# Values of an attention block: from four small products behind copied key columns to one transposed product, a doubled copy and four transposes

## The chip, the cores and the metric

The kernel runs on 1 core of a Trainium2 chip. The metric is the device time of one execution in microseconds (us), lower is better. The kernel before has a median of 179.54 us over 3 runs (179.24 to 180.86).

## The reference

The input is x, 4 batches of 512 tokens of width 128, all float32. Two residual layers follow one another, each around a layer norm before and one after.

The first layer is dilated segment attention with 16 heads of width 8. The tokens are put in a snake order and cut into 4 segments of 128 queries. Each query of a segment sees only every second key of its own segment, 64 keys:

```
qkv = x @ w_qkv.T                       # q, k, v: 4 x 512 x 16 x 8 each, in snake order
kd  = kh.reshape(B, H, S, SEG, hd)[:, :, :, ::2]     # 64 keys of each 128
vd  = vh.reshape(B, H, S, SEG, hd)[:, :, :, ::2]
o   = softmax(qh * hd**-0.5 @ kd^T) @ vd
x   = x + layernorm(o @ w_out.T)
```

The second layer is a mixture of experts over the same 2,048 tokens: 8 experts of width 128, the best two weighted, and a gated shared expert. It takes the second half of the time, and the change does not touch it.

## The kernel before

**Tiles.** A batch b is the unit of work. Its normalised x is transposed into one PSUM bank (x_T, L343), and split in two parts of lower precision whose sum is the float32 value: xTh (ScalarE, x_high, L737) and xTl (VectorE, x_low, L1047). Every float32 product of the projections is then three products of the fast float32r form (split3, L355): high by high, low weight by high, high by low. qkv (L360) makes the queries of all 512 tokens, transposed, in bank PBk, and the keys of every second token, transposed, in bank PA. These are split again: qch and kch by ScalarE (qk_high, L752), qcl and kcl by VectorE (qk_low, L1054). Products with selection matrices spread the heads over 4 groups of 96 rows: select_k (L371) for the keys, copied out by ScalarE (k_rows, L780), select_q (L387) for the queries, copied out by ScalarE for groups 0 to 2 and by VectorE for group 3 (q_rows, L774 and L1079). VectorE makes the blocks Kb out of the keys (k_blocks, L1061).

**Values.** The values are wanted with the key on the partition, and twice: partitions 0 to 63 and 64 to 127 hold the same 64 keys of a segment. In the kernel before, GpSimd makes the tiles xkh and xkl for that (key_columns, L268): every second column of xTh and xTl, 64 for each segment, written twice side by side. values(b) (L397) then multiplies them by the weight of the values, 3 products for each of 4 segments, 12 with 128 columns each, into PBk. ScalarE copies the result into Vb (v_blocks, L787), masked.

**Attention.** scores_q (L408) gives scores with the query on the partition, from which VectorE takes the maxima (maxima, L1086). max_split (L1093) writes them as a high and a low part into Mq, max_T (L426) transposes Mq, and both engines copy the result behind the queries (max_rows). scores_k (L434), with the key on the partition, then gives scores less their maximum. ScalarE takes the exponential (exps, L807), attend (L450) multiplies by the values, attend_T (L466) transposes back and VectorE divides (divide, L1102). output_T and project finish the layer, residual and residual2 add and normalise.

**Order.** Each engine has one queue, in the order written out by hand from L523 (TensorE), L832 (ScalarE), L1170 (VectorE) and L292 (GpSimd). Semaphores tie them together. Before the loop stand batch 0 in full up to its maxima, and batch 1 up to its key rows. Pass i of the loop (i = 0, 1, 2) does the second half of the attention of batch i, the scores and values of batch i + 1, and x_T, qkv and select_k of batch i + 2, where there is one. In a pass TensorE has values(i + 1) after the second of four score tiles, and qkv(i + 2) after the third; ScalarE has normalise_x(i + 3), v_blocks(i + 1) and x_high(i + 2) one after the other, and qk_high(i + 2) after its last exponentials. After the loop comes the mixture of experts, in which the second half of batch 3's attention is threaded.

**GpSimd's queue** holds few things: the powers (a reciprocal square root by a power, powers, L285), key_columns, and w_low (L264): the low parts of the router's weights (rwl), of the shared expert's (gul) and, as the last thing of i = 0 and behind key_columns(2), of the 8 experts' first weights (w1l, 1,024 columns). Later it adds the weighted outputs of some experts (add_weighted, L300).

**Banks.** PA and PBk are each used in turn by qkv, select_k, select_q and, before, PBk by values and PA by x_T. Who may write is told by the waits at the head of each function.

Of the kernel before, what the change touches and what calls it, by code (L numbers as in the profile page):

```python
# [16 lines left out]
F32 = mybir.dt.float32  # L17
# [6 lines left out]
P = 128  # L24
# [65 lines left out]
def program(nc, x, w_qkvT, w_outT, router_w, w1, w2, gate_up, down, gate_w, xp, consts, out):  # L90
    with ExitStack() as ctx:
# [3 lines left out]
        def sem(name):  # L95
# [17 lines left out]
        kcl = sb("kcl", [P, KB], F32R)  # L113
        xkh = sb("xkh", [P, NT, P], F32R)
        xkl = sb("xkl", [P, NT, P], F32R)
        Qs = sb("Qs", [P, 2, G, T], F32R)
# [64 lines left out]
                 "w1hs w1ls guhs guls rwhs rwls rwz "  # L181
# [74 lines left out]
        def _(pool):  # L256
# [10 lines left out]

            def key_columns(b):  # L268

                if b >= 1:  # L270
                    pool.wait_ge(S["v_ps"], b)
                for to, src, done in ((xkh, xTh, "xh"), (xkl, xTl, "xl")):
                    pool.wait_ge(S[done], b + 1)
                    nc.gpsimd.tensor_copy(
                        to[:].rearrange("p s (two k) -> p s two k", two=2),
                        src[:, 0:T:2].rearrange("p (s k) -> p s k", s=NT).unsqueeze(2)
                        .to_broadcast([P, NT, 2, KEYS])).then_inc(S["xk"], 1)

            def router_exp(b):
# [13 lines left out]
            powers(0, 1)  # L293
            key_columns(0)
            powers(0, 2)
            key_columns(1)
            powers(0, 3)
# [10 lines left out]
            for i in range(B):  # L308
                if i >= 1:
                    powers(1, i - 1)  # L310
                if i + 2 < B:
                    key_columns(i + 2)
                if i >= 1:
                    powers(2, i - 1)
                if i == B - 1:
                    add_weighted(0)
                if i == 0:
                    w_low(w1l[:], w1n[:], w1h[:], S["w1hs"], 1, S["w1ls"])
# [16 lines left out]
        def _(pe):  # L335
# [7 lines left out]
            def x_T(b):  # L343
                if b == 0:
                    pe.wait_ge(ld_id, 16)
                if b >= 1:
                    pe.wait_ge(S["qs_a"], 3 * b)
                if b >= 3:
                    pe.wait_ge(S["yc"], b - 2)
                for t in range(NT):  # L350
                    pe.wait_ge(S["xn"], NT * b + t + 1)
                    i = tp(PA[:, t * P:(t + 1) * P], XN[:, b % 2, t], ident)
                i.then_inc(S["xT_ps"], 1)
# [6 lines left out]
            def qkv(b):  # L360
                pe.wait_ge(S["xh"], b + 1)
                pe.wait_ge(S["xl"], b + 1)
                if b == 0:
                    pe.wait_ge(S["wTh"], 1)
                    pe.wait_ge(S["wTl"], 1)
                else:
                    pe.wait_ge(S["vb"], 2 * b)
                split3(PBk[:], wqkvh[:, 0], wqkvl[:, 0], xTh[:], xTl[:]).then_inc(S["qc"], 1)
                split3(PA[:, 0:KB], wqkvh[:, 1], wqkvl[:, 1], xTh[:, 0:T:2], xTl[:, 0:T:2]).then_inc(S["kc"], 1)

            def select_k(b):  # L371
# [5 lines left out]
                for half in range(2):  # L377
                    if half == 1:
                        pe.wait_ge(S["qh"], b + 1)
                        pe.wait_ge(S["ql"], b + 1)  # L380
                    for g in (0, 1):
                        o = (PA, PBk)[half][0:MROW, g * KB:(g + 1) * KB]
                        mm(o, sel[:, 2 * half + g, 4:7], kch[:], start=True, stop=False)
# [3 lines left out]
            def select_q(b, g):  # L387
# [3 lines left out]
                else:  # L391
                    pe.wait_ge(S["qs_a"], 3 * b + g - 1)
                o = (PA, PBk)[g % 2][0:MROW, :]
                mm(o, sel[:, g, 0:3], qch[:], start=True, stop=False)
                mm(o, sel[:, g, 2:5], qcl[:], start=False, stop=True).then_inc(S["qs_ps"], 1)  # L395

            def values(b):  # L397

                pe.wait_ge(S["qs_d"], b + 1)
                pe.wait_ge(S["xk"], 2 * b + 2)  # L400
                for s in range(NT):
                    o = PBk[:, s * P:(s + 1) * P]
                    mm(o, xkh[:, s], wqkvh[:, 2], start=True, stop=False)
                    mm(o, xkh[:, s], wqkvl[:, 2], start=False, stop=False)
                    i = mm(o, xkl[:, s], wqkvh[:, 2], start=False, stop=True)
                i.then_inc(S["v_ps"], 1)
# [77 lines left out]
            def project(b):  # L484
# [3 lines left out]
                if b < B - 2:  # L488
                    pe.wait_ge(S["qs_a"], 3 * (b + 3))
                elif b < B - 1:  # L490
# [93 lines left out]
            def hidden(n, wh, wl, b):  # L584

                if b == 0:
                    if n == 0:
                        pe.wait_ge(S["vb"], 2 * B)
                        pe.wait_ge(S["qs_a"], 3 * B)
                        pe.wait_ge(S["yc"], B - 2)  # L590
# [132 lines left out]
        def _(act):  # L723
# [13 lines left out]
            def x_high(b):  # L737
                act.wait_ge(S["xT_ps"], b + 1)
                if b >= 1:
                    act.wait_ge(S["kc"], b)  # L740
                    act.wait_ge(S["xk"], 2 * b)
                A(xTh[:], PA[:], ACT.Copy).then_inc(S["xh"], 1)
# [8 lines left out]

            def qk_high(b):  # L752
                act.wait_ge(S["qc"], b + 1)
                if b >= 1:
                    act.wait_ge(S["qs_ps"], G * b)
                A(qch[:], PBk[:], ACT.Copy, scale=QSCALE).then_inc(S["qh"], 1)
                act.wait_ge(S["kc"], b + 1)
                if b >= 1:
                    act.wait_ge(S["ks_ps"], 2 * b)
                A(kch[:], PA[:, 0:KB], ACT.Copy).then_inc(S["kh"], 1)  # L760

# [12 lines left out]
            def q_rows(b, g):  # L774
                if b >= 2:
                    act.wait_ge(S["s2"], 8 * (b - 1))
                act.wait_ge(S["qs_ps"], G * b + g + 1)
                A(Qs[0:MROW, b % 2, g], (PA, PBk)[g % 2][0:MROW, :], ACT.Copy).then_inc(S["qs_a"], 1)  # L778

            def k_rows(b, half):  # L780
                act.wait_ge(S["ks_ps"], 2 * b + half + 1)
                if b >= 1:
                    act.wait_ge(S["kb_d"], HG * b)
                A(Ks[0:MROW, 2 * half:2 * half + 2], (PA, PBk)[half][0:MROW, :].rearrange(  # L784
                    "p (g n) -> p g n", g=2), ACT.Copy).then_inc(S["ks"], 1)
# [218 lines left out]
        def _(dve):  # L1004
# [42 lines left out]
            def x_low(b):  # L1047
                dve.wait_ge(S["xh"], b + 1)
                if b >= 1:
                    dve.wait_ge(S["kc"], b)  # L1050
                    dve.wait_ge(S["xk"], 2 * b)
                V.tensor_tensor(xTl[:], PA[:], xTh[:].bitcast(F32), ALU.subtract).then_inc(S["xl"], 1)

            def qk_low(b):  # L1054
                dve.wait_ge(S["qh"], b + 1)
                V.scalar_tensor_tensor(out=qcl[:], in0=PBk[:], scalar=QSCALE, in1=qch[:].bitcast(F32),  # L1056
                                       op0=ALU.mult, op1=ALU.subtract).then_inc(S["ql"], 1)
                dve.wait_ge(S["kh"], b + 1)
                V.tensor_tensor(kcl[:], PA[:, 0:KB], kch[:].bitcast(F32), ALU.subtract).then_inc(S["kl"], 1)

# [18 lines left out]
            def q_rows(b):  # L1079
# [3 lines left out]
                dve.wait_ge(S["qs_ps"], G * b + G)  # L1083
                V.tensor_copy(Qs[0:MROW, b % 2, G - 1], PBk[0:MROW, :]).then_inc(S["qs_d"], 1)

# [328 lines left out]
```

## Time and profile before

| what | number |
|---|---|
| median of 3 runs | 179.54 us (179.24 to 180.86) |
| the profiled execution's own time | 180.58 us |
| span from its first to its last instruction | 178.6 us |
| TensorE matmuls, busy | 154.3 us, 86% of the span |
| VectorE, busy | 132.1 us, 74% |
| ScalarE, busy | 112.9 us, 63% |
| GpSimd, busy | 48.6 us, 27% |
| the chain that ended last, by engine | TensorE 59%, VectorE 26%, ScalarE 5%, issue 4% |
| mean granted TensorE clock | 0.98 of full speed |

The opening (up to about 31 us) is followed by the three passes, which begin near 32, 50 and 70 us, and by the experts from about 90 us on. The profiled execution took 2.0 us more than its span, which is what lies around the program. PE in a row is TensorE, DVE is VectorE, ACT is ScalarE and POOL is GpSimd. A busy share says little about a single stage here, because the limits change from stage to stage; the chain of waits and the order in time say which engine a stage hangs on.

### The profile page before, as it was taken

Reading aid. Unit: us, or ns where it says so; the run is one execution under the profiler, and the core shown is the slowest. Engines: PE = TensorE matmul, PEld = TensorE weight load, DVE = VectorE, ACT = ScalarE, POOL = GpSimd, SP = SyncE. Lnnn points to the kernel's source line nnn. Section 1 sums busy time; section 2 is a strip of 40 time slices with the busy share of each in tenths; the row PEclk is TensorE's granted clock in tenths of the full one; section 3 lists DMA queues with packets and bytes.
Section 4 is the critical chain, followed back from the end, with each engine's and each line's share of the span. In section 5 each row is a group of like instructions: output and inputs, shape, how many; then the busy total and the mean of one; then the engine's idle time right before and its main releaser. Section 6 shows DMA issues by size and latency. Waiting matters only on the chain.

```text
span 178.6 us, 3657 instructions
## 1 busy us (share of the span) xinstructions
PE 154.3 (86%) x1204; PEld 130.6 (73%) x1204; DVE 132.1 (74%) x499; ACT 112.9 (63%) x264; POOL 48.6 (27%) x47
## 2 busy tenths in 40 slices
PE   6987777799769988699789999999999899999920
PEld 5654656698549966699478886989997899979920
DVE  1738689954784799668956885858999963996793
ACT  4366448795658647864487659954778376846803
POOL 4250224008000330002200220239743079402211
PEclk9999999999999999999969999999999999999995
DMA  5999500000000000000000000000000200020102
GB/s 169 285 290 232 90 2 4 0 2 4 0 0 0 4 0 4 0 0 6 0 2 0 4 0 0 4 0 2 4 0 0 61 4 2 0 59 4 46 13 59
DMA packets 10753, 6.03 MB, mean 34 GB/s; under 512 B 880, under 2 KB 10736, under 8 KB 10736
## 3 DMA queue, kind: packets, MB, share of 16 engines
q1 hardware_dynamic: 10064, 5.48, 13.1%
q10 hardware_dynamic: 672, 0.33, 0.6%
q8 instruction: 10, 0.16, 0.4%
q14 instruction: 7, 0.06, 0.1%
HBM read 3.71 MB, written 1.05 MB: 27 GB/s over the span
## 4 chain that ended last, share of the span: by engine, by line
PE 59%; DVE 26%; ACT 5%; issue 4%; DMA 2%; POOL 1%; POOLq 0%; ACTq 0%; DVEq 0%
PE bank L629 15%; PE bank L445 7%; PE bank L356 6%; DVE negm L1090 5%; PE bank L358 5%; PE bank L357 5%; DVE Kb L1067 5%; PE bank L422 3%; PE bank L462 3%; DVE ST L1017 3%; DMA XP<-in_x_snake 2%; PE bank L495 2%; DVE X L1238 2%; DVE qcl L1056 1%; PE bank L481 1%
## 5 line engine op out<-in xcount | busy, mean ns | idle before, releaser
L290 POOL TENSOR_TENSOR RS<-VE,nhalf 128x4 f32<-128x4 f32 x15 | 15.4, 1026 | 86.0 <-DVE VE L1022 86.0
L1238 DVE SCALAR_TENSOR_TENSOR X<-bank,CW,X 128x128 f32<-128x128 f32 x80 | 22.5, 343 | 7.8 <-PE bank L629 7.7
L1090 DVE TENSOR_REDUCE negm<-bank 128x8 f32<-128x512 f32 x32 | 20.7, 685 | 8.5 <-PE bank L422 8.5
L629 PEld LDWEIGHTS bank<-w2n,Pr 128*128 128x128 f32 x192 | 25.0, 191 | 2.0
L629 PE MATMUL bank<-w2n,Pr 128*128 128x128 f32 x192 | 25.1, 275 | 0.0
L813 ACT ACTIVATE Pr<-bank 128x512 f32<-128x512 f32 x32 | 17.9, 599 | 10.5 <-PE bank L445 10.5
L920 ACT ACTIVATE Pr<-bank 128x512 f32<-128x512 f32 x27 | 16.3, 605 | 11.9 <-PE bank L358 11.8
L445 PE MATMUL bank<-Qs,Kb 128*128 128x128 f32 x128 | 17.8, 276 | 0.1
L445 PEld LDWEIGHTS bank<-Qs,Kb 128*128 128x128 f32 x128 | 16.4, 192 | 1.2 <-issue 0.7
L356 PE MATMUL bank<-XH,w1h 128*128 128x512 f32 x32 | 15.1, 473 | 0.0
L306 POOL TENSOR_TENSOR Tm<-Tm 128x512 f32<-128x512 f32 x7 | 9.0, 1291 | 20.6 <-ACT Tm L935 20.6
L935 ACT ACTIVATE Tm<-bank,CW 128x128 f32<-128x128 f32 x44 | 12.6, 370 | 2.6 <-PE bank L629 2.6
L341 PE MATMUL bank<-Y 128*128 128x256 f32 x36 | 11.8, 481 | 1.5 <-DVE Y L1170 1.5
L422 PE MATMUL bank<-Kb,Qs 96*128 96x256 f32 x64 | 12.0, 304 | 1.0 <-DVE Kb L1067 0.8
L358 PE MATMUL bank<-XL,w1h 128*128 128x512 f32 x32 | 12.6, 394 | 0.0
L357 PE MATMUL bank<-XH,w1l 128*128 128x512 f32 x32 | 12.6, 394 | 0.0
L283 POOL TENSOR_TENSOR EX<-base,DL 128x36 f32<-128x36 f32 x2 | 12.3, 6132 | 0.9 <-DVE DL L1139 0.9
L1067 DVE TENSOR_SCALAR Kb<-Ks,cst 96x1024 fp32r<-96x1024 f32 x16 | 10.9, 744 | 0.8 <-ACT Ks L784 0.8
L422 PEld LDWEIGHTS bank<-Kb,Qs 96*128 96x128 f32 x64 | 8.9, 189 | 3.4 <-issue 2.2
L341 PEld LDWEIGHTS bank<-Y 128*128 128x128 f32 x36 | 8.7, 252 | 3.0 <-DVE Y L1170 1.4
L462 PE MATMUL bank<-Pr,Vb 128*32 128x128 f32 x256 | 10.3, 279 | 0.0
L778 ACT ACTIVATE Qs<-bank 96x512 fp32r<-96x512 f32 x12 | 6.9, 591 | 3.7 <-PE bank L395 3.6
(142 smaller groups left out, 362.1 us busy)
## 6 DMA issues: line engine op xcount, KB each, us to landing
X<-in_L_attn_x SPq DMA_DIRECT2D x4, 256.0 KB, 5.1
Kb<-kone SPq DMA_DIRECT2D x8, 128.0 KB, 5.3
XP<-in_x_snake SPq DMA_DIRECT2D x3, 256.0 KB, 4.5
out<-XN SPq DMA_DIRECT2D x3, 256.0 KB, 2.3
w1n<-in_L_ffn_w SPq DMA_DIRECT2D x1, 512.0 KB, 5.2
w2n<-in_L_ffn_w SPq DMA_DIRECT2D x1, 512.0 KB, 6.5
XP<-in_x_snake ACTq DMA_DIRECT2D x1, 256.0 KB, 3.7
out<-XN SPq DMA_DIRECT2D x2, 128.0 KB, 1.8
```

The lines of the kernel that those rows point to most:

```text
L341: mm(bank_[:, 0:width], Y[:, 0], Y[:].rearrange("p t d -> p (t d)")[:, 0:width], start=True, stop=True)
L356: mm(out_, wh, vh, start=True, stop=False)
L357: mm(out_, wl, vh, start=False, stop=False)
L358: return mm(out_, wh, vl, start=False, stop=True)
L422: i = mm(S1[n % 2][:, j * 256:(j + 1) * 256], Qs[0:MROW, b % 2, g, s * P:(s + 1) * P], Kb[0:MROW, b % 2, g, s], start=True, stop=True)
L445: i = mm(S2[s2_bank(n)][:, j * P:(j + 1) * P], Kb[:, b % 2, g, s, 2 * pr:2 * pr + 2], Qs[:, b % 2, g, s * P:(s + 1) * P], start=True, stop ...
L629: i = mm(ps[output_bank(n, s)][:, s * P:(s + 1) * P], lhs[:, s * P:(s + 1) * P], w, start=True, stop=True)
L813: A(Pr[:, n % 4], bank(S2[s2_bank(n)], 4), ACT.Exp).then_inc(S["ex"], 1)
L920: A((hs0 if b == 0 else hs)[:, k % 3 if k >= 0 else 3], ps[hidden_bank(n)][:], ACT.Silu).then_inc(S["sh"], 1)
L1067: V.tensor_scalar(Kb[0:MROW, b % 2, :, :, h].rearrange("p g s k -> p (g s) k"), Ks[0:MROW].bitcast(F32).rearrange("p g (s k) -> p (g s) k" ...
L1090: V.tensor_reduce(negm[:, b % 2, s, 8 * half:8 * half + 8], bank(S1[n % 2], 8, KEYS), AX.X, ALU.max, negate=True).then_inc(S["mx"], 1)
L1238: V.scalar_tensor_tensor(out=acc[:, b, t], in0=ps[output_bank(n)][:, t * P:(t + 1) * P], scalar=CW[:, b, t, k:k + 1], in1=acc[:, b, t], op ...
```

## The change

The tiles xkh and xkl, and GpSimd's key_columns with all their calls and waits, go. qkv now begins with the keys and then makes the values of every second token, transposed, beside the keys in PA; the queries come last. One semaphore (kv) tells that both are there. ScalarE copies the keys' high part first, then the queries', and then the values into a new float32 tile vT, [128, segment, 2, 64]: each segment's 64 columns twice, side by side. VectorE takes the keys' low part first. values(b) is now four transposes of vT into PBk. Because the values lie in PA until they are copied, select_k and select_q use the two banks the other way round: PBk first, PA second. VectorE's share of the queries' rows so comes out of PA and no longer out of PBk, and the waits of x_T, values, project and the first expert product are changed to suit.

```diff
+        vT = sb("vT", [P, NT, 2, KEYS])
-            def key_columns(b):
-                if b >= 1:
-                    pool.wait_ge(S["v_ps"], b)
-                for to, src, done in ((xkh, xTh, "xh"), (xkl, xTl, "xl")):
-                    pool.wait_ge(S[done], b + 1)
-                    nc.gpsimd.tensor_copy(...).then_inc(S["xk"], 1)
...
             powers(0, 1)
-            key_columns(0)
             powers(0, 2)
-            key_columns(1)
             powers(0, 3)
             w_low(rwl[:], rwn[:], rwh[:], S["rwhs"], 1, S["rwls"])
             w_low(gul[:], gun[:], guh[:], S["guhs"], 1, S["guls"])
...
-                if i + 2 < B:
-                    key_columns(i + 2)
...
@@ x_T
-                    pe.wait_ge(S["qs_a"], 3 * b)
+                    pe.wait_ge(S["qs_d"], b)
@@ qkv
-                else:
+                split3(PA[:, 0:KB], wqkvh[:, 1], wqkvl[:, 1], xTh[:, 0:T:2], xTl[:, 0:T:2])
+                split3(PA[:, KB:2 * KB], wqkvh[:, 2], wqkvl[:, 2], xTh[:, 0:T:2], xTl[:, 0:T:2]).then_inc(S["kv"], 1)
+                if b >= 1:
                     pe.wait_ge(S["vb"], 2 * b)
                 split3(PBk[:], wqkvh[:, 0], wqkvl[:, 0], xTh[:], xTl[:]).then_inc(S["qc"], 1)
-                split3(PA[:, 0:KB], wqkvh[:, 1], wqkvl[:, 1], xTh[:, 0:T:2], xTl[:, 0:T:2]).then_inc(S["kc"], 1)
@@ select_k
                 for half in range(2):
-                    if half == 1:
+                    if half == 0:
                         pe.wait_ge(S["qh"], b + 1)
                         pe.wait_ge(S["ql"], b + 1)
+                    else:
+                        pe.wait_ge(S["vtd"], b + 1)
                     for g in (0, 1):
-                        o = (PA, PBk)[half][0:MROW, g * KB:(g + 1) * KB]
+                        o = (PBk, PA)[half][0:MROW, g * KB:(g + 1) * KB]
@@ select_q
-                o = (PA, PBk)[g % 2][0:MROW, :]
+                o = (PBk, PA)[g % 2][0:MROW, :]
@@ values
-                pe.wait_ge(S["qs_d"], b + 1)
-                pe.wait_ge(S["xk"], 2 * b + 2)
+                pe.wait_ge(S["qs_a"], 3 * b + 3)
                 for s in range(NT):
-                    o = PBk[:, s * P:(s + 1) * P]
-                    mm(o, xkh[:, s], wqkvh[:, 2], start=True, stop=False)
-                    mm(o, xkh[:, s], wqkvl[:, 2], start=False, stop=False)
-                    i = mm(o, xkl[:, s], wqkvh[:, 2], start=False, stop=True)
+                    i = tp(PBk[:, s * P:(s + 1) * P], vT[:, s].rearrange("p two k -> p (two k)"), ident)
@@ x_high on ScalarE, and x_low on VectorE alike
-                    act.wait_ge(S["kc"], b)
-                    act.wait_ge(S["xk"], 2 * b)
+                    act.wait_ge(S["qc"], b)
@@ qk_high
+                act.wait_ge(S["kv"], b + 1)
+                if b >= 1:
+                    act.wait_ge(S["ks_ps"], 2 * b)
+                A(kch[:], PA[:, 0:KB], ACT.Copy).then_inc(S["kh"], 1)
                 act.wait_ge(S["qc"], b + 1)
                 if b >= 1:
                     act.wait_ge(S["qs_ps"], G * b)
                 A(qch[:], PBk[:], ACT.Copy, scale=QSCALE).then_inc(S["qh"], 1)
-                act.wait_ge(S["kc"], b + 1)
+                act.wait_ge(S["kl"], b + 1)
                 if b >= 1:
-                    act.wait_ge(S["ks_ps"], 2 * b)
-                A(kch[:], PA[:, 0:KB], ACT.Copy).then_inc(S["kh"], 1)
+                    act.wait_ge(S["v_ps"], b)
+                A(vT[:], PA[:, KB:2 * KB].rearrange("p (s k) -> p s k", s=NT).unsqueeze(2)
+                  .to_broadcast([P, NT, 2, KEYS]), ACT.Copy).then_inc(S["vtd"], 1)
@@ qk_low
+                dve.wait_ge(S["kh"], b + 1)
+                V.tensor_tensor(kcl[:], PA[:, 0:KB], kch[:].bitcast(F32), ALU.subtract).then_inc(S["kl"], 1)
                 dve.wait_ge(S["qh"], b + 1)
                 V.scalar_tensor_tensor(out=qcl[:], in0=PBk[:], scalar=QSCALE, in1=qch[:].bitcast(F32), ...)
-                dve.wait_ge(S["kh"], b + 1)
-                V.tensor_tensor(kcl[:], PA[:, 0:KB], kch[:].bitcast(F32), ALU.subtract).then_inc(S["kl"], 1)
@@ q_rows on VectorE
-                V.tensor_copy(Qs[0:MROW, b % 2, G - 1], PBk[0:MROW, :]).then_inc(S["qs_d"], 1)
+                V.tensor_copy(Qs[0:MROW, b % 2, G - 1], PA[0:MROW, :]).then_inc(S["qs_d"], 1)
```

## Rows read from the trace of the kernel before

**Rows 1.** Chain that ended last, in order of time: start, length, what (0 to 32 us).

```profile
11.88 0.61 ACT qch L756
12.57 0.69 DVE qcl L1056
13.27 0.34 DVE kcl L1059
...
20.22 0.33 PE bank L403
...
22.10 0.70 DVE negm L1090
...
30.27 0.79 DVE Mq L1097
31.36 0.67 PE bank L431 x4
```

**Rows 2.** Timeline, opening: start, length, engine, line, operation, count, [idle before, releaser].

```profile
10.10 1.05 ACT L839 ACTIVATE kone<-cst 32x1024 fp32r<-32x1024 f32 x1
...
23.97 0.47 PE L356 MATMUL bank<-xTh,wqkvh 128*128 128x512 f32 x1
...
24.74 0.40 PE L356 MATMUL bank<-xTh,wqkvh 128*128 128x256 f32 x1
...
25.43 0.65 PE L422 MATMUL bank<-Kb,Qs 96*128 96x256 f32 x4
...
28.43 1.05 ACT L858 ACTIVATE w1h<-w1n 128x1024 fp32r<-128x1024 f32 x1
```

**Rows 3.** Timeline, pass 0.

```profile
37.97 0.23 PE L403 MATMUL bank<-wqkvh,xkh 128*128 128x128 f32 x1
...
39.26 0.62 PE L352 MATMUL bank<-cst,XN 128*128 128x128 f32 x4
39.46 0.84 ACT L797 ACTIVATE Vb<-bank,cst 128x256 f32<-128x256 f32 x2
...
40.82 0.69 DVE L1052 TENSOR_TENSOR xTl<-bank,xTh 128x512 fp32r<-128x512 f32 x1 [1.60 <-ACT xTh L742]
...
42.04 0.40 PE L356 MATMUL bank<-xTh,wqkvh 128*128 128x512 f32 x1
...
43.42 1.03 PE L445 MATMUL bank<-Qs,Kb 128*128 128x128 f32 x8
```

**Rows 4.** Timeline, pass 1.

```profile
61.11 0.69 DVE L1052 TENSOR_TENSOR xTl<-bank,xTh 128x512 fp32r<-128x512 f32 x1 [0.21 <-ACT xTh L742]
62.30 1.29 DVE L1090 TENSOR_REDUCE negm<-bank 128x8 f32<-128x512 f32 x2 [0.50 <-PE bank L422]
...
64.33 1.08 ACT L813 ACTIVATE Pr<-bank 128x512 f32<-128x512 f32 x2 [2.00 <-PE bank L445]
...
66.01 0.68 DVE L1056 SCALAR_TENSOR_TENSOR qcl<-bank,qch 128x512 fp32r<-128x512 f32 x1
```

**Rows 5.** Timeline, pass 2, VectorE.

```profile
82.79 1.29 DVE L1090 TENSOR_REDUCE negm<-bank 128x8 f32<-128x512 f32 x2 [0.84 <-PE bank L422]
```

**Rows 6.** Timeline of GpSimd alone.

```profile
30.27 0.73 POOL L266 TENSOR_TENSOR gul<-gun,guh 128x256 fp32r<-128x256 f32 x1
...
42.17 2.40 POOL L266 TENSOR_TENSOR w1l<-w1n,w1h 128x1024 fp32r<-128x1024 f32 x1
...
132.75 1.29 POOL L306 TENSOR_TENSOR Tm<-Tm 128x512 f32<-128x512 f32 x1 [0.60 <-ACT Tm L935]
```

**Rows 7.** Lines L1097 and L1151: durations in ns, min/median/max, first and last start.

```profile
L1097 DVE CAST Mq<-negm x4: 195/196/777, 30.3 to 89.2; 128x64 fp32r<-128x64 f32 x4
...
L1151 DVE TENSOR_TENSOR PB<-EX,nmx x4: 191/192/1262, 96.8 to 154.0; 128x32 f32<-128x32 f32 x4
```

**Rows 8.** Timeline of VectorE in the experts.

```profile
132.83 1.26 DVE L1151 TENSOR_TENSOR PB<-EX,nmx 128x32 f32<-128x32 f32 x1
```

**Rows 9.** Busy time by stretch: PE, PEld, DVE, ACT, POOL, granted clock, DMA share, GB/s.

```profile
88.00:90.00 2.00, 0.93 (x19) 0.45 (x12) 1.90 (x7) 1.50 (x5) 0.00 (x0) 0.85 0.00 0
90.00:91.00 1.00, 1.00 (x5) 1.00 (x6) 0.42 (x1) 0.64 (x4) 0.00 (x0) 0.50 0.00 0
```

More of the change, by code:

```diff
@@ L113, in program @@
         kcl = sb("kcl", [P, KB], F32R)
-        xkh = sb("xkh", [P, NT, P], F32R)
-        xkl = sb("xkl", [P, NT, P], F32R)
+        vT = sb("vT", [P, NT, 2, KEYS])
         Qs = sb("Qs", [P, 2, G, T], F32R)
@@ L266, in w_low @@
                 nc.gpsimd.tensor_tensor(lo, full, hi.bitcast(F32), ALU.subtract).then_inc(signal, 1)
-            def key_columns(b):
-                if b >= 1:
-                    pool.wait_ge(S["v_ps"], b)
-                for to, src, done in ((xkh, xTh, "xh"), (xkl, xTl, "xl")):
-                    pool.wait_ge(S[done], b + 1)
[L274 to L277, printed above, removed]
             def router_exp(b):
@@ L488, in project @@
                 if b < B - 2:
-                    pe.wait_ge(S["qs_a"], 3 * (b + 3))
+                    pe.wait_ge(S["qs_d"], b + 3)
                 elif b < B - 1:
@@ L588, in hidden @@
                         pe.wait_ge(S["vb"], 2 * B)
-                        pe.wait_ge(S["qs_a"], 3 * B)
+                        pe.wait_ge(S["qs_d"], B)
                         pe.wait_ge(S["yc"], B - 2)
@@ L777, in q_rows @@
                 act.wait_ge(S["qs_ps"], G * b + g + 1)
-                A(Qs[0:MROW, b % 2, g], (PA, PBk)[g % 2][0:MROW, :], ACT.Copy).then_inc(S["qs_a"], 1)
+                A(Qs[0:MROW, b % 2, g], (PBk, PA)[g % 2][0:MROW, :], ACT.Copy).then_inc(S["qs_a"], 1)
             def k_rows(b, half):
@@ L783, in k_rows @@
                     act.wait_ge(S["kb_d"], HG * b)
-                A(Ks[0:MROW, 2 * half:2 * half + 2], (PA, PBk)[half][0:MROW, :].rearrange(
+                A(Ks[0:MROW, 2 * half:2 * half + 2], (PBk, PA)[half][0:MROW, :].rearrange(
                     "p (g n) -> p g n", g=2), ACT.Copy).then_inc(S["ks"], 1)
@@ L1049, in x_low @@
                 if b >= 1:
-                    dve.wait_ge(S["kc"], b)
-                    dve.wait_ge(S["xk"], 2 * b)
+                    dve.wait_ge(S["qc"], b)
                 V.tensor_tensor(xTl[:], PA[:], xTh[:].bitcast(F32), ALU.subtract).then_inc(S["xl"], 1)
             def qk_low(b):
+                dve.wait_ge(S["kh"], b + 1)
+                V.tensor_tensor(kcl[:], PA[:, 0:KB], kch[:].bitcast(F32), ALU.subtract).then_inc(S["kl"], 1)
                 dve.wait_ge(S["qh"], b + 1)
```

2 rows, old and new, of the table names are left out of this document.

## The prediction, made before the change was run

> **What bounds the kernel now.** I read the chain of waits first, then the order in time of the four engines around each place where the chain changes engine, then GpSimd's queue, and last the lines whose longest instruction stands far from their median. The change touches three kinds of stretches. In the opening one dependence follows another: ScalarE's copy of the queries, VectorE's low parts, select_k, and later VectorE waiting for scores that stand behind values(0) on TensorE [rows 1]. In the passes TensorE is dense in the first half of each pass, where values(i + 1) and qkv(i + 2) lie, and VectorE and ScalarE set the pace in the second half, where qk_low, the maxima and k_blocks follow one another. From about 90 us on the experts keep TensorE full, and nothing of the change lies there. So a microsecond won or lost in the opening or in a pass reaches the end only if the engine that waits there has nothing else to wait for. The last link before pass 0 is narrow: the maxima's split on VectorE (L1097, L1099), then max_T on TensorE [rows 1].
>
> **The change part by part.**
>
> *1. Opening, the queries come last.* Three products of 256 columns, read with a step of two, take 25.43 − 24.74 = 0.69 us; three of 512 columns in a row take 24.74 − 23.97 = 0.77 [rows 2]. The new value products read the same stepped columns, so I price three at 0.69. By column count alone it would be half of 0.77, 0.38; that is the lower bound, the upper one is 0.77. Keys and values now stand ahead of the queries: 2 × 0.69 = 1.38 us later. In return the keys' low part (0.34) no longer stands behind the queries' (0.69) [rows 1], because ScalarE and VectorE do the keys while TensorE does the queries. Net +1.04 for batch 0, and +1.04 again for batch 1, whose qkv feeds the same chain.
>
> *2. Opening, values(0).* Its first product starts at 20.22, as soon as VectorE has copied its query rows, and the maxima behind it start at 22.10 [rows 1]. Twelve products take 39.26 − 37.97 = 1.29 us [rows 3]. Now values(0) waits for ScalarE's rows, which come earlier, and its transposes run while VectorE is still busy with k_blocks. Gain 1.3 us, all of it on the chain. The opening sums to 1.04 − 1.3 + 1.04 = +0.8.
>
> *3. The new copy.* vT is a copy of 128 x 512 from PSUM by ScalarE. The nearest row is qch, 0.61 [rows 1]. The bounds are 0.42 (half of the two masked copies, 0.84 [rows 3]) and 1.05 (the copy kone, which also repeats its input [rows 2]). It begins when qch ends, beside VectorE's qcl of 0.69 that select_k's first half waits for, and only the second half waits for vT. I price it at nothing. Without that cover it would be 0.6 in each of four batches. Behind it on ScalarE stands attended(i, 2), which TensorE needs only after select_k, and k_rows, which waits for select_k itself.
>
> *4. Pass 0.* Four transposes last 0.62 with the tail of the last, about 0.42 from start to start of what follows [rows 3], against 1.29: TensorE wins 0.87, with 0.4 to 0.62 as bounds of the transposes. But qkv(2) waits for xTl. VectorE idled 1.60 us before x_low at 40.82, waiting for ScalarE's x_high, and ScalarE had come to v_blocks (39.46) straight from normalise_x(3) and to x_high straight from v_blocks. That does not move. xTl is ready at 40.82 + 0.69 = 41.51, qkv(2) started at 42.04 [rows 3] and can start about 0.3 earlier, with a handover of 0.2. The value products then add 0.69 before scores_k(0, 3) (43.42), on which the last exponentials hang. Behind those, kch, qch, qcl replace qch, qcl, kcl: the same sum. Net +0.4.
>
> *5. Pass 1.* No normalise_x stands before v_blocks here, so the 0.87 reaches VectorE, up to its idle 0.21 + 0.50 = 0.71 [rows 4]. qkv(3) stood directly behind the scores that started the maxima at 62.30; it now starts when xTl is there, 0.21 earlier than before (61.59) and a handover later, so at about 61.7: 0.6 earlier, and with 0.69 of value products 0.1 later at its end. The exponentials at 64.33 move with it. VectorE is free 0.7 earlier but finds no kch: exponentials until 65.5, kch, qch until 66.4, qcl until 67.1. Before, qcl started at 66.01 because VectorE was late, and 0.68 + 0.34 on it was done at 67.0 [rows 1, 4]. What VectorE wins is given back to ScalarE. Net +0.1.
>
> *6. Pass 2* has no qkv. VectorE idled 0.84 before the maxima at 82.79, waiting for scores behind values(3) [rows 5]; TensorE's 0.87 fills that. Net −0.8.
>
> *7. GpSimd's queue.* Eight copies leave an engine that nobody waits for, except values(b), so they are worth nothing themselves. But key_columns(2), which waited for x_high(2), was what kept w1l back until 42.17 [rows 6]. Without it w1l follows gul at once, for 2.40 us. Its input w1h is ready at 28.43 + 1.05 = 29.48 [rows 2]; with the copy of vT and select_k shifted it is about 0.6 later and still in time for the end of gul, 31.00 plus the opening's shift. Exactly there stands VectorE's split of the maxima. The trace shows what meeting costs: L1097, a copy within SBUF that takes 195 ns elsewhere, began with gul at 30.27, lasted 777 ns and ended with it [rows 1, 6, 7]. L1151, a two-input operation on SBUF tiles with a median of 192 ns, took 1.26 us in the one place where it began with GpSimd's addition (132.83 against 132.75, 1.29 long) [rows 6 to 8]. L1099, the second half of the split, is of that form and waits for L1097. Both gul and the split hang on the statistics of batch 3, so they shift together. I expect L1097 to end with gul, w1l to start in the gap, and L1099 to stay blocked until w1l ends: 31.0 + 2.4 = 33.4 instead of about 31.3, +2.1. Bounds: 0 (VectorE gets in each time) and 2.4. max_T, max_rows and the selection behind it wait for it, and k_blocks is late by the same, so there is no slack to take it up.
>
> The Trainium skill says this in words (SBUF — State Buffer, "Who interferes with whom"): VectorE copies in their two-port mode and operations with two SBUF inputs share a port pair with GpSimd, the first to start holds it for its whole instruction and the other waits. By that rule the earlier w1l costs its rest, about 2 us; without it the change would come out near +0.5. The stretched rows above agree with the rule.
>
> **The sum.** 0.8 + 0.4 + 0.1 − 0.8 + 2.1 = +2.6. On the profiled execution (span 178.6, own time 180.58) that is 183.2. That execution is 1.0 above the median of 179.54, so I forecast 182.1 for the median. What can be told from no change is about 1% of 179.5, 1.8 us.
>
> **Rivals.**
> *A. The forecast,* w1l meets the split. Chance 0.50. With the unknown prices it spans 180.9 to 183.2 (value products down to 0.38 in four places is −1.2; pass 0 and 1 off by 0.5 each way). A small part lies under the 1% line.
> *B. The wait also costs clock.* The granted clock was 0.85 at 88 to 90 us, where TensorE was busy 0.93 of 2 us, and 0.50 at 90 to 91 [rows 9]. The new wait leaves TensorE with nearly nothing for some 3 us. At half clock for 3 us, dense work loses up to 1.5: 183.6. For it: the gap is longer than any around 88. Against: the work behind it is first paced by ScalarE. Chance 0.12.
> *C. No collision.* VectorE keeps the port while its queue is full of such work, and w1l waits instead. Then only +0.5 remains: 180.0. For it: nothing shows who wins when both wait. Against: L1099 must wait for L1097's signal, which leaves a gap. Chance 0.28.
> *D. Faster.* The mechanism is the shorter values step: 1.3 + 3 × 0.87 = 3.9 us leave TensorE, and if the three new products cost only what their columns do (0.38) and disappear in the waits of passes 0 and 1, the opening costs 2 × (0.76 − 0.34) = 0.8, and the time is 179.54 − 3.9 + 0.8 = 176.4, or 177.5 with pass 0 held by ScalarE as above. It decides if w1l does not collide and the stepped read is not what made 0.69 out of 0.38. The 1.60 of idle time before x_low speaks against it [rows 3]. Chance 0.10.
>
> **How the numbers follow.** The time is that of A, 182.1. The range goes down to 179.2, which takes in C, and up to 183.8, which takes in B; D and the tails, under 0.2, are left out. Slower by over 1%: nine tenths of A, and B, 0.57. Within 1%: C and the rest of A, 0.33. Faster: D, 0.10.
>
> **What would show it.** Step 7 is right if w1l starts with the end of gul and L1099 (or L1097) lasts over 2 us; with L1099 at 0.23 and w1l early, C is right. Steps 1 and 2: select_k(0) about 1.0 later, the second maxima of batch 0 about 0.3 earlier than 22.10. Step 3: TensorE never waits for vT. Step 4: x_low(2) still waits for ScalarE. Step 6: the idle 0.84 gone. A granted clock under 1 before 40 us means B. The forecast is wrong if w1l does not follow gul, or if max_T does not wait for it.

## The result and the profile after

The changed kernel is slower: a ratio of 1.0193 to the kernel before, 95% interval 1.0136 to 1.025, so about 3.4 us on 179.44, or 182.9. The forecast was 182.1 with a range of 179.2 to 183.8. The median over all six executions is 185.65 us, because three of them took 187.9 to 188.7 at a mean granted clock of 0.93 and are left out of the ratio; the profiled one (188.66, span 186.8) is of these, so its total may not be set against the 178.6 of before, only its stretches.

The chain of waits of the changed kernel, in order of time (start, length, what), where it answers to [rows 1]:

```profile
13.37 0.61 ACT qch L742
14.00 0.70 DVE qcl L1044
...
20.89 0.44 PE bank L388 x4
...
31.16 0.78 DVE Mq L1083
31.97 2.30 DVE Mq L1085
34.32 1.13 PE bank L414 x4
```

The queries' copy comes 1.5 us later than in [rows 1], and the keys' low part is gone from behind the queries'. The values still stand in the chain, with 0.44 us of transposes where the twelve products stood. The split's first half is as long as before. Its second half is now 2.30 us, and max_T(0) starts at 34.32 instead of 31.36. In the timeline of the kernel before that second half was

```profile
31.08 0.23 DVE L1099 TENSOR_TENSOR Mq<-negm,Mq 128x64 fp32r<-128x64 f32 x1
```

GpSimd's timeline, and then those of VectorE and TensorE, at the same place (start, length, engine, line, operation; in brackets the idle time before and who ended it):

```profile
31.16 0.72 POOL L265 TENSOR_TENSOR gul<-gun,guh 128x256 fp32r<-128x256 f32 x1
31.84 2.34 POOL L265 TENSOR_TENSOR w1l<-w1n,w1h 128x1024 fp32r<-128x1024 f32 x1
```

```profile
31.97 2.29 DVE L1085 TENSOR_TENSOR Mq<-negm,Mq 128x64 fp32r<-128x64 f32 x1
34.19 2.73 DVE L1053 TENSOR_SCALAR Kb<-Ks,cst 96x1024 fp32r<-96x1024 f32 x4
34.32 1.12 PE L414 MATMUL bank<-cst,Mq 128*128 128x128 f32 x4 [3.26 <-DVE Mq L1085]
```

w1l starts as gul ends, at 31.84 and no longer at 42.17 [rows 6]. It ends at 34.18. VectorE's operation on 64 columns, issued at 31.97, ends at 34.26, and TensorE stood idle for 3.26 us.

What followed stands in the busy time by stretch (stretch, its length, PE, PEld, DVE, ACT and POOL busy with counts, granted clock, DMA share, GB/s), as in [rows 9]:

```profile
32.00:34.00 2.00, 0.00 (x0) 0.00 (x0) 2.00 (x1) 0.40 (x1) 2.00 (x1) 0.87 0.00 0
34.00:36.00 2.00, 1.68 (x6) 1.47 (x7) 2.00 (x4) 0.53 (x2) 0.18 (x1) 0.50 0.00 0
...
44.00:46.00 2.00, 2.00 (x12) 2.00 (x11) 1.29 (x2) 1.94 (x7) 0.00 (x0) 0.50 0.01 4
46.00:48.00 2.00, 2.00 (x20) 1.83 (x23) 0.69 (x1) 1.84 (x5) 0.00 (x0) 0.72 0.00 0
48.00:50.00 2.00, 2.00 (x25) 1.71 (x18) 1.04 (x2) 0.68 (x2) 0.00 (x0) 1.00 0.00 0
```

TensorE did nothing from 32 to 34, and its granted clock fell inside that stretch and stayed at 1.2 GHz, half of 2.4, until about 47 us. Four transposes last 1.12 us instead of 0.67 [rows 1].

### The profile page after: what moved, and what is told of

Read it like the earlier page. It is cut to its first block, busy times and chain, and to the rows that moved or that the text cites. A ratio compares the mean times of both kernels' runs of the same rounds, so it can differ in the third digit from the quotient of the medians.

```text
span 186.8 us, 3609 instructions
## 1 busy us (share of the span) xinstructions
PE 161.7 (87%) x1184; PEld 136.3 (73%) x1184; DVE 134.6 (72%) x499; ACT 115.8 (62%) x268; POOL 43.5 (23%) x39
## 3 DMA queue, kind: packets, MB, share of 16 engines
HBM read 3.71 MB, written 1.05 MB: 25 GB/s over the span
## 4 chain that ended last, share of the span: by engine, by line
PE 66%; DVE 19%; ACT 6%; issue 4%; DMA 2%; POOL 1%; POOLq 0%; ACTq 0%; DVEq 0%
PE bank L612 15%; PE bank L428 8%; PE bank L340 6%; PE bank L342 6%; PE bank L341 6%; PE bank L405 5%; DVE Kb L1053 4%; PE bank L445 4%; DVE negm L1076 3%; DMA XP<-in_x_snake 2%; PE bank L478 2%; PE bank L458 2%; DVE X L1224 2%; DVE qcl L1044 1%; PE bank L464 1%
## 5 line engine op out<-in xcount | busy, mean ns | idle before, releaser
L278 POOL TENSOR_TENSOR RS<-VE,nhalf 128x4 f32<-128x4 f32 x15 | 15.4, 1026 | 111.9 <-DVE VE L1009 111.9
L428 PE MATMUL bank<-Qs,Kb 128*128 128x128 f32 x128 | 20.4, 304 | 0.1
L428 PEld LDWEIGHTS bank<-Qs,Kb 128*128 128x128 f32 x128 | 19.1, 221 | 1.4 <-issue 0.7
L405 PE MATMUL bank<-Kb,Qs 96*128 96x256 f32 x64 | 13.4, 331 | 1.0 <-DVE Kb L1053 0.8
L405 PEld LDWEIGHTS bank<-Kb,Qs 96*128 96x128 f32 x64 | 10.0, 214 | 4.1 <-issue 2.8
L325 PE MATMUL bank<-Y 128*128 128x256 f32 x36 | 11.2, 458 | 1.5 <-DVE Y L1156 1.5
L445 PE MATMUL bank<-Pr,Vb 128*32 128x128 f32 x256 | 11.6, 305 | 0.0
L325 PEld LDWEIGHTS bank<-Y 128*128 128x128 f32 x36 | 8.2, 239 | 2.8 <-DVE Y L1156 1.4
```

The costliest lines, as they stand in the source:

```text
L325: mm(bank_[:, 0:width], Y[:, 0], Y[:].rearrange("p t d -> p (t d)")[:, 0:width], start=True, stop=True)
L405: i = mm(S1[n % 2][:, j * 256:(j + 1) * 256], Qs[0:MROW, b % 2, g, s * P:(s + 1) * P], Kb[0:MROW, b % 2, g, s], start=True, stop=True)
L428: i = mm(S2[s2_bank(n)][:, j * P:(j + 1) * P], Kb[:, b % 2, g, s, 2 * pr:2 * pr + 2], Qs[:, b % 2, g, s * P:(s + 1) * P], start=True, stop ...
L445: i = mm(PC[j * VW:(j + 1) * VW, (s % 2) * 2 * P + half * P:(s % 2) * 2 * P + (half + 1) * P], Vb[:, b % 2, s, half * 4 + j], Pr[:, n % 4, ...
```

## The experiments

**Holding w1l back.**

```diff
@@ of the changed kernel, GpSimd
                 if i == 0:
+                    pool.wait_ge(S["xl"], 3)
                     w_low(w1l[:], w1n[:], w1h[:], S["w1hs"], 1, S["w1ls"])
```

> The changed kernel, with one wait more on GpSimd: the low part of the experts' weights (w1l) waits until x_low of batch 2 is done, as it did before the change. Theory (w1l holds up the second half of the maxima's split): that operation is back at about 0.23 us instead of 2.29, TensorE's wait before max_T(0) falls from 3.26 to about 1.2 us, the granted clock stays full between 32 and 48 us, and the time is that of the kernel before plus 0.5, about 180.0. Rival 1 (the price is that of the new order of keys, values, queries and of the copy, the collision is only beside it): still 182.5 or more. Rival 2 (the clock drops anyway, because transposes have taken the place of products): the split is short again but the clock is at half somewhere before 60 us, 181 to 182.5.

Measured: ratio 1.0015 to the kernel before (0.9977 to 1.0053). The split and max_T(0) in its timelines of VectorE and TensorE:

```profile
31.00 0.77 DVE L1084 CAST Mq<-negm 128x64 fp32r<-128x64 f32 x1
31.81 0.23 DVE L1086 TENSOR_TENSOR Mq<-negm,Mq 128x64 fp32r<-128x64 f32 x1
32.09 0.66 PE L415 MATMUL bank<-cst,Mq 128*128 128x128 f32 x4 [1.19 <-DVE Mq L1086]
```

The second half is back at 0.23, TensorE waits 1.19 instead of 3.26, and the clock is full from 32 to 48. One wait on GpSimd takes away the whole slowdown that the ratio shows; rival 1 and rival 2 are out. The rest of the change comes to nothing that this ratio can tell from zero. What it can't tell stands in the last section.

**The other side: only w1l moved, in the kernel before.**

```diff
             w_low(gul[:], gun[:], guh[:], S["guhs"], 1, S["guls"])
+            w_low(w1l[:], w1n[:], w1h[:], S["w1hs"], 1, S["w1ls"])
...
-                if i == 0:
-                    w_low(w1l[:], w1n[:], w1h[:], S["w1hs"], 1, S["w1ls"])
```

> The kernel before, with one thing moved: w1l stands directly behind gul in GpSimd's queue, ahead of the key columns of batch 2. Nothing else of the change. Theory: the second half of the maxima's split (L1099) lasts about 2.3 us, max_T(0) is 2.1 us later, and the time is 2.1 us above the kernel before without a drop of the clock (181.6), up to 3.6 above it with one (183.1). Rival (the change's own reordering is what costs): no more than 0.3 us above the kernel before.

Measured: ratio 1.0157 (1.0087 to 1.0227), that is 182.7, with three of six executions at 188.8 to 189.0. The VectorE and TensorE timelines of its profiled execution (181.88):

```profile
31.18 2.29 DVE L1098 TENSOR_TENSOR Mq<-negm,Mq 128x64 fp32r<-128x64 f32 x1
...
33.52 1.12 PE L430 MATMUL bank<-cst,Mq 128*128 128x128 f32 x4 [3.26 <-DVE Mq L1098]
```

The same 2.29, the same 3.26 of waiting, without anything else of the change. The clock fell here too, at about 33 us, but only until about 37. VectorE's first reciprocal of pass 0 starts at 49.21, against 46.58 in the kernel before: 2.6 later, of which 2.16 was there at max_T(0) (33.52 against 31.36). The short half-clock stretch, which lies between the two marks, accounts for the other 0.5.

**Keeping TensorE at work through the wait.** 12 calls of idle products first, then 6.

```diff
@@ of the changed kernel, TensorE
                 select_q(i + 1, 0)
+                if i == 0:
+                    warm_up(12, 256, PD)        # 6 in the second
                 max_T(i)
```

> The changed kernel with 12 idle products of 256 columns (of zeros, about 0.22 us each, 2.6 us in all) on TensorE between select_q(1, 0) and max_T(0), where it waits for the split; their result is read by nobody. Theory (two costs, the wait and the half clock that follows it): the split's second half still lasts 2.3 us, the clock stays full until 50 us, and the time is 2.6 above the kernel before, about 182.0, with a smaller spread between runs than the changed kernel's 183.0 to 188.7. Rival (the half clock costs nothing, as the stretch is paced by other engines): the same time as the changed kernel's shorter runs, 183.1. Rival (the spread has another cause): still runs at 188.

Measured with 12: ratio 1.0193 (1.0143 to 1.0243), executions 182.5 to 184.3. The expected 182.0 was missed, through a mistake in the experiment: I took a call for one matmul, and it is two. Its timeline of TensorE:

```profile
30.82 5.34 PE L325 MATMUL bank<-Y 128*128 128x256 f32 x24
36.00 0.60 PE L414 MATMUL bank<-cst,Mq 128*128 128x128 f32 x4
```

24 matmuls held max_T(0) off until 36.00, 1.7 us longer than the split did. That the time is still no worse than that of the changed kernel I put down to the clock, which is full here from 30 to 50 us.

> The experiment with idle products again, with 6 calls instead of 12: each call of 256 float32 columns runs as two matmuls, so 12 had lasted 5.3 us and themselves put max_T(0) off to 36.0. Six last 2.6 us and end before the split does. Theory (two costs: the wait, about 2.1 us, and the half clock after it): max_T(0) at about 34.3 as in the changed kernel, full clock until 48 us, time 1.7 below the experiment with 12, about 181.5 to 182.3, and no runs at 188. Rival (the filler's gain in the clock was an accident of the longer one): runs at 188 come back.

Measured with 6: ratio 1.0152 (1.01 to 1.0204), executions 181.1 to 183.8, none of six at 188. The VectorE and TensorE timelines of its profiled execution (181.09, span 179.3, clock 0.988):

```profile
31.86 2.30 DVE L1087 TENSOR_TENSOR Mq<-negm,Mq 128x64 fp32r<-128x64 f32 x1
...
34.21 0.66 PE L414 MATMUL bank<-cst,Mq 128*128 128x128 f32 x4 [0.69 <-DVE Mq L1087]
...
49.59 0.35 DVE L1094 RECIPROCAL rden<-bank 128x32 f32<-128x32 f32 x1
```

The wait is unchanged and max_T(0) comes 2.12 later than in the first experiment (34.21 against 32.09). The clock is full. From max_T(0) to the first reciprocal of pass 0 are 49.59 − 34.21 = 15.4 us; in the changed kernel's profiled execution that reciprocal starts at 54.16, 19.8 after max_T(0). So the half clock of that execution cost 4.5 us in pass 0 alone. In every profile that has the wait it costs 2.1 us at max_T(0), and the clock something on top that differs from one execution to the next. In time the gain of the idle products is less clear: the ratios, 1.0152 and 1.0193, have intervals that overlap.

**The price of the value products.** In all the next ones w1l is held back.

```diff
@@ qkv
+                split3(PA[:, KB:2 * KB], wqkvh[:, 2], wqkvl[:, 2], xTh[:, 0:T:2], xTl[:, 0:T:2])
                 split3(PA[:, KB:2 * KB], wqkvh[:, 2], ..., xTl[:, 0:T:2]).then_inc(S["kv"], 1)
```

> The first experiment (w1l held back) with the three value products of qkv made twice, the second time over the first. Theory (0.69 us for three, all on the chain in the opening and in pass 0, and in pass 1 because qkv(3) starts only when xTl is there): +0.69 at select_k(0), +1.38 at max_T(0), +2.1 after pass 0 and +2.8 after pass 1 against the first experiment, 182.9 to 183.3 in all. Rival 1 (columns alone, 0.38): +1.5. Rival 2 (the products hide in passes 0 and 1): +1.4 from the opening only.

Measured: ratio 1.0167 (1.0102 to 1.0231). In its profiled execution all began 0.4 later (x_low(0) at 10.50 against 10.09). Less that, select_k(0) is 0.66 later than in the first experiment, max_T(0) 1.37, the first reciprocal of pass 0 2.05, that of pass 1 2.7. Each three products cost 0.66 to 0.71 in every one of the four places, and nothing hides them. Both rivals fall. The theory holds; in time the second copy of the products costs 2.7 us (1.0167 against 1.0015).

**The price of the doubled copy.**

```diff
+        vT2 = sb("vT2", [P, NT, 2, KEYS])
@@ qk_high
+                A(vT2[:], PA[:, KB:2 * KB].rearrange("p (s k) -> p s k", s=NT).unsqueeze(2)
+                  .to_broadcast([P, NT, 2, KEYS]), ACT.Copy)
                 A(vT[:], PA[:, KB:2 * KB]...
```

> The first experiment with ScalarE's doubled copy of the values made twice (once into a tile nobody reads, then into vT). Theory (the copy lies beside the queries' low part on VectorE and costs nothing, but has little room: it ends 0.2 us before that one): the second one shows, select_k's second half waits about 0.1 to 0.4 us in each of four batches, so +0.3 to +1.2 us. Rival 1 (wide cover): the same time within 0.3. Rival 2 (the copy was on the chain all along): +0.6 four times, +2.4.

Measured: ratio 1.0013 (0.9971 to 1.0054), and in the profile select_k(0) at 14.72 (14.69 in the first experiment), max_T(0) at 32.12 (32.09), the reciprocals of the three passes at 47.50, 67.80 and 86.43 (47.47, 67.76, 86.41). Rival 1 is right, and my own expectation missed: even two copies are covered. The second ends at 14.82, and the second half of select_k, which alone waits for it, starts only about 0.5 us after the first.

**The old wait of the values put back.**

```diff
@@ values
                 pe.wait_ge(S["qs_a"], 3 * b + 3)
+                pe.wait_ge(S["qs_d"], b + 1)
```

> The first experiment (w1l held back) with the old wait of values(b) on VectorE's query rows put back, beside the new one. Theory (in the opening, values stand between VectorE's rows and the scores it waits for next): the second maxima of batch 0 start about 0.45 us later (four transposes instead of none; before the change it was twelve products, 1.3), max_T(0) and everything after it the same 0.3 to 0.45 later, nothing in the passes, +0.4 in all. Rival (the order of the queue hides it): no change.

Measured: ratio 1.0013 (0.998 to 1.0046), which says nothing against the first experiment. The timelines of TensorE and VectorE do:

```profile
21.31 0.63 PE L390 MATMUL bank<-cst,vT 128*128 128x128 f32 x4 [0.51 <-DVE Qs L1072]
22.22 0.69 DVE L1078 TENSOR_REDUCE negm<-bank 128x8 f32<-128x512 f32 x1 [0.45 <-PE bank L407]
```

The transposes stand again behind VectorE's query rows, VectorE waits 0.45, and the split starts at 31.50 instead of 31.00, 0.43 later when the execution's later start is taken off (x_low(0) at 10.16 against 10.09). The step's mechanism is shown. The total can't show it: the intervals reach 0.6 us to either side, and executions of one kernel lie on levels more than a microsecond apart (last section).

**Queries first again.** With w1l held back.

```diff
@@ qkv
+                split3(PBk[:], wqkvh[:, 0], wqkvl[:, 0], xTh[:], xTl[:]).then_inc(S["qc"], 1)
                 split3(PA[:, 0:KB], wqkvh[:, 1], ...)
                 split3(PA[:, KB:2 * KB], wqkvh[:, 2], ...).then_inc(S["kv"], 1)
-                split3(PBk[:], ...)
@@ qk_high: qch, then kch, then vT        @@ qk_low: qcl, then kcl
@@ x_high, x_low
-                    wait_ge(S["qc"], b)
+                    wait_ge(S["kv"], b)
```

> The kernel of the first experiment (w1l held back) with the queries' three products first again, then keys, then values, and the copies and low parts in the order queries, keys, values. Theory (keys and values ahead of the queries cost 1.04 us per batch of the opening): select_k(0) and select_k(1) come about 0.6 us earlier than with the queries last, the passes change by less than 0.3, and the time is about 1.0 below the first experiment, 179.0. Rival (the queries' place does not matter, since the last of the low parts ends at the same time either way): the same as the first experiment within 0.3.

Measured: ratio 0.9961 (0.9922 to 0.9999), where the first experiment had 1.0015 in the same comparison: about 1.0 us less. The opening of this execution began 0.35 later (x_low(0) at 10.44); less that, select_k(0) is 0.4 earlier than with the queries last and max_T(0) 0.9. I had expected 0.6 for each of the two batches; 0.45 is what they gave. The keys' copy still waits for kv, which only the value products signal: it starts at 13.56, after 0.76 us of waiting, and the keys' low part behind it. The rival falls.

**All low parts held back, too.** rwl and gul stand directly ahead of w1l, behind the same wait.

> The fourth experiment (queries first, w1l held back) with the two small low parts, of the router's weights and of the shared expert's (rwl, gul), held back with w1l. Theory (the port is also what made the first half of the split 777 ns in the kernel before): that operation is back at 0.2 us, max_T(0) comes 0.58 us earlier than in the fourth experiment, and the time is 0.6 below it, about 178.5 to 179.1, faster than the kernel before. Rival (the first half was slow for another reason, such as the first write to Mq): it stays at 0.77 and the time is that of the fourth experiment.

Measured: ratio 0.991 (0.9874 to 0.9946), faster than the kernel before. The timelines of VectorE and TensorE:

```profile
30.05 0.19 DVE L1084 CAST Mq<-negm 128x64 fp32r<-128x64 f32 x1
30.27 0.23 DVE L1086 TENSOR_TENSOR Mq<-negm,Mq 128x64 fp32r<-128x64 f32 x1
30.55 0.66 PE L415 MATMUL bank<-cst,Mq 128*128 128x128 f32 x4 [0.55 <-DVE Mq L1086]
```

The first half of the split takes 0.19 us, as it does everywhere but at this place in the kernel before [rows 7]. max_T(0) is 0.96 earlier than in the fourth experiment, 0.39 of it because this execution began earlier (x_low(0) at 10.05 against 10.44), 0.57 from the first half of the split. The rival, a slow first write to Mq, falls: nothing about that write was changed.

**Idle products at the second low point of the clock.** The same kernel, with this on TensorE at the end of the last pass:

```diff
+                if i == B - 2:
+                    pe.wait_ge(S["vb"], 2 * B)
+                    warm_up(2, 256, PBk)
                 attend_T(i, 2)
                 attend(i, 3)
+                if i == B - 2:
+                    warm_up(1, 256, PBk)
                 attend_T(i, 3)
+                if i == B - 2:
+                    warm_up(1, 256, PBk)
```

> The eighth experiment (queries first, all low parts held back) with four calls of idle products at the end of pass 2 on TensorE, in the waits before attend_T(2, 2), attend_T(2, 3) and max_T(3), where every profile with a clock near 0.98 shows a stretch at half clock beginning at 89 to 92 us. Theory (that stretch costs about 1.3 us and comes from these waits): the clock stays full there, runs gather at the lower of the two levels (177.0 to 177.5 in span for the kernel before), and the time is 0.5 to 1.0 below the eighth experiment, about 177.7. Rival (the idle products push the real work off by as much as they save): the same within 0.3, or slower by up to 0.5.

Measured: ratio 0.992 (0.9879 to 0.9961), not to be told from 0.991 without them. The profiled execution has the full clock from 84 to 94 and a span of 175.8, the shortest of the profiled ones; the eighth experiment's shortest, without idle products, was 175.7. Five of 12 executions lie at 177.5 to 177.7, the others between 178.8 and 180.6. But this doesn't show that the idle products kept the clock up. The fifth experiment's profile has no idle products at this place, has the full clock there too, and takes as long from the last pass's reciprocal to the end: 179.3 − 88.51 = 90.8 against 175.8 − 85.04 = 90.8. And in the eighth experiment's profile the clock had fallen before the place where they stand:

```profile
84.00:86.00 2.00, 2.00 (x21) 1.25 (x21) 1.90 (x12) 0.85 (x3) 0.89 (x1) 0.50 0.00 0
```

It fell at about 83 us. The first idle products of the ninth (its timeline of TensorE) start later:

```profile
85.25 1.03 PE L326 MATMUL bank<-Y 128*128 128x256 f32 x4
```

By its rows TensorE was also busy through every microsecond from 76 to 83 there, so the waits named in the theory, which come later, didn't bring that drop. Nor do all profiles near 0.98 have it at 89 to 92, as I had written: in the fourth experiment (0.979) it begins at 84.5, and in the second (0.982) there is none. So the theory isn't shown, and in time the rival's "the same within 0.3" is what was measured. Both of these last kernels beat the kernel before, by 0.9% and 0.8% with intervals clear of 1.

## Why the prediction was right, step by step

The shifts are read against the kernel before at four marks: the start of max_T(0) (31.36 before), and VectorE's first reciprocal in each pass (46.58, 66.94, 86.50 before). The first experiment is the change without the collision.

| steps | forecast | first experiment, shift at the mark | so the step |
|---|---|---|---|
| 1, 2, opening | +0.8 | +0.73 at max_T(0) | +0.73 |
| 4, pass 0 | +0.4 | +0.89 (47.47) | +0.16 |
| 5, pass 1 | +0.1 | +0.82 (67.76) | −0.07 |
| 6, pass 2 | −0.8 | −0.09 (86.41) | −0.91 |
| sum without step 7 | +0.5 | | −0.1 |
| 7, the wait | +2.1 | 34.21 − 32.09, second experiment with idle products | +2.1 |
| the clock | 0 in the forecast, up to 1.5 as case B | pass 0 in the profiles of the second experiment and of the changed kernel | 0.5 and 4.5 |

*Steps 1 and 2* were sized right, step 2 not for the reason given. select_k(0) moved from 13.74 to 14.84, of which 0.13 is the execution's later start: +0.97 for 1.04. The second maxima of batch 0 ended at 22.61 and not at 22.79, 0.2 earlier, or 0.3 with that start taken off, as forecast. The doubled value products show that 0.69 was the right price for three stepped products, and not 0.38. Why 256 stepped columns cost nearly as much as 512 in a row was not tested; select_k's products of 256 columns in a row start 0.11 to 0.13 us apart, the stepped ones 0.22 to 0.24. Step 2's gain of 1.3 came out as 1.30: between the first scores of batch 0 and the next, TensorE took 21.61 − 18.46 = 3.15 us before and 21.26 − 19.41 = 1.85 in the first experiment. But the transposes did not run beside k_blocks, which had ended at 19.27, and they did not leave the chain:

```profile
20.59 0.60 PE L389 MATMUL bank<-cst,vT 128*128 128x128 f32 x4
```

About 0.9 of the 1.30 is that transposes are shorter than twelve products, and 0.42 is TensorE's wait for VectorE's query rows, which stood ahead of the products in the kernel before:

```profile
20.22 0.33 PE L403 MATMUL bank<-wqkvh,xkh 128*128 128x128 f32 x1 [0.42 <-DVE Qs L1084]
```

The forecast had left out this wait and the transposes' own 0.44. The two cancel, so the exact 1.3 is luck.

*Step 3* was right with more room than argued: the copy lasts 0.59, and the seventh experiment shows that even two are covered.

*Step 4* was right in its mechanism and too high by 0.25. x_low(2) still waits for ScalarE, here in the first experiment's timelines of VectorE and TensorE:

```profile
41.41 0.69 DVE L1039 TENSOR_TENSOR xTl<-bank,xTh 128x512 fp32r<-128x512 f32 x1 [1.46 <-ACT xTh L725]
...
42.25 0.45 PE L341 MATMUL bank<-xTh,wqkvh 128*128 128x256 f32 x1 [0.18 <-DVE xTl L1039]
```

but it came 0.59 later than in [rows 3], not the 0.73 of the opening, and the handover was 0.15 and not 0.2.

*Step 5* was right: the idle times before x_low(3) and the maxima of [rows 4] are gone, and what VectorE won was spent waiting for kch (first experiment):

```profile
66.66 0.42 DVE L1043 TENSOR_TENSOR kcl<-bank,kch 128x256 fp32r<-128x256 f32 x1 [0.53 <-ACT kch L739]
```

*Step 6* was right: the 0.84 of [rows 5] is gone, and the maxima follow x3_low at once.

*Step 7* was right in its parts: w1l with the end of gul, the first half of the split ending with gul, w1l starting in the gap, the second half blocked until w1l ended, 2.1 us at max_T(0). Its input w1h was ready at 29.33 + 1.05 = 30.38, 0.9 later than before and not 0.6, and still in time. Moving w1l alone in the kernel before gives the same rows. The rule that the prediction gives from the Trainium skill (SBUF — State Buffer, "Who interferes with whom"), by which the one that starts second waits until the first is done, agrees with what was measured: 2.29 us beside w1l against 0.23 without it, and 0.77 beside gul against 0.19 without it. The runs show who was held up and for how long. No run shows that it is a port that does it.

The cases: A came true with part of B. The three shorter executions of the changed kernel lie at 183.0 to 183.4 with a granted clock of 0.961 to 0.971. The shortest with the wait and a nearly full clock is 181.09 (0.988, six idle calls). So up to 2 us of them are clock, but none of the three was profiled, and where in them the clock fell is open. B had the right mechanism (the clock drops in the new wait) and the wrong length: I counted 3 us at half clock, as around 90 us in the kernel before, and in the profiled execution it stayed for 13. The unused 0.6 of the forecast sum (+0.5 where −0.1 was measured) and the clock left out of it partly cancel. With the measured −0.1 the sum would have given 181.5, and the other 1.4 of the 182.9 would be the clock. So the agreement of 182.1 with 182.9 is better than its parts, and in part luck.

What stays open: why the half clock lasts about 3 us after one such wait (the kernel before with w1l early, profiled) and 13 after another (the changed kernel). In both TensorE had waited 3.26 us.

## What to carry to other kernels

When a step goes from a queue, look at what stood behind it there: its wait may have been the only thing that kept a long operation from meeting a short one on the critical chain. Large weight preparations on GpSimd belong where VectorE works from PSUM or waits: in the first experiment w1l (42.18, 2.40 us) lay beside two maxima out of PSUM, which together took 1.28 us (42.02), against 1.28 or 1.29 elsewhere. A line whose longest instruction is several times its median is the place in a profile where such meetings show. Moving products of values ahead of the queries costs their full length where nothing else is ready, so the operand on the longest chain goes first (about 0.45 us for each batch of the opening here).

## What the runs showed that I had not expected

One wait of about 3 us on TensorE can cost more in clock (4.5 us in pass 0 of the changed kernel's profiled execution) than in waiting (2.1). In the two kernels that have it and nothing to fill it, six of 12 executions took 188 to 189 us; in the two with idle products in its place none of 12 did (181.1 to 184.3). In the profiled execution of the changed kernel the clock fell a second time at 91 us and stayed at half until about 102. Against the filled kernel (six calls) that stretch cost 2.8 us (186.8 − 93.18 = 93.6 from the last pass's reciprocal to the end, against 179.3 − 88.51 = 90.8), after the 4.5 in pass 0. Such a second stretch doesn't need the new wait: in the seventh experiment's profile, where max_T(0) waits 1.19, the clock is at half from 85 to 95.

The kernel before has levels of its own. Its executions in these comparisons gather at 178.9 to 179.9 with a clock of mostly 0.987 to 0.991, and at 180.3 to 181.0 with mostly 0.98. The profiled one, with the drop of [rows 9], is of the second kind. The profiles tell what the levels are: between 30 and 105 us there is no stretch at half clock where the mean clock is 0.985 to 0.988 (the third, fifth and ninth experiments), one of about 3 us at 0.979 to 0.982 (the kernel before and the first, second, fourth and tenth experiments), one of about 7 at 0.971 (the sixth) and one of about 10 at 0.962 to 0.963 (the seventh and eighth). Variants of the changed kernel reach the last of these levels, and the kernel before did not: three of the first experiment's 12 executions took 181.9 to 182.0 at 0.962 to 0.963, none of the kernel before's 66 in these comparisons more than 181.04. Over all its executions the first experiment's mean is 0.8 us above that of the kernel before (180.7 against 179.95), where the ratio says 0.15%. Why the changed kernels get longer stretches is open. A gain of half a microsecond can't be read from such times and can be read from the marks of one trace: the seventh experiment's marks agree with the first's to 0.04 us up to 86 us, though the two executions took 181.87 and 180.70.
